# First attention: two heads on the array's row halves, from fp32r stacks turned octet by octet

**Trace summary.** One profiled execution on the slowest core, in us unless ns is written; L12 is line 12 of the kernel. 1 busy time (PEld: TensorE's weight loads), 2 busy tenths in 40 slices (PEclk: granted clock), 3 DMA queues, 4 the chain that ended last, 5 costly groups with the idle time before them and its releaser, 6 DMA issues. The chain is left out here.

```text
span 525.2 us, 9612 instructions; the slowest of 8 cores (518.0 to 525.2 us)
## 1 busy us (share of the span) xinstructions
PE 410.5 (78%) x3518; PEld 263.3 (50%) x3521; DVE 350.8 (67%) x1057; ACT 296.6 (56%) x575; POOL 177.9 (34%) x298
## 2 busy tenths in 40 slices
PE   0983968788998998988645785989999999974234
PEld 0571644444545545544424243867777777643013
DVE  3766867988889889773326777665555655643494
ACT  1456935988788788784015575354455444542364
POOL 7000086484483573023400251133344333301020
PEclk9975995999999999999767688899999999998556
DMA  8950455566810000000030000000000000000200
GB/s 188 316 166 0 84 143 52 57 81 153 188 14 2 2 2 1 2 2 1 1 106 6 1 1 0 1 1 2 1 1 2 1 1 2 1 1 16 35 0 30
DMA packets 65968, 21.85 MB, mean 42 GB/s; under 512 B 53939, under 2 KB 63562, under 8 KB 65922
## 3 DMA queue, kind: packets, MB, share of 16 engines
q1 hardware_dynamic: 64650, 19.77, 17.6%
q10 hardware_dynamic: 1272, 1.48, 1.2%
HBM read 17.76 MB, written 3.48 MB: 40 GB/s over the span
## 5 line engine op out<-in xcount | busy, mean ns | idle before, releaser
L1008 ACT ACTIVATE heads_e<-heads_psB 128x512 f32<-128x512 f32 (+3 forms) x160 | 85.8, 560 | 24.5 <-PE heads_psB L1179 22.8
L1970 ACT ACTIVATE attn_e<-attn_psS,attn_negm 128x709 f32<-128x709 f32 (+5 forms) x96 | 55.0, 582 | 66.7 <-DVE attn_negm L2014 66.7
L2014 DVE TENSOR_REDUCE attn_negm<-attn_psS 128x1 f32<-128x709 f32 (+5 forms) x96 | 48.8, 556 | 35.7 <-PE attn_psS L2107 35.7
L1179 PE MATMUL heads_psB<-heads_qT,heads_kT 98*128 98x197 bf16 (+2 forms) x320 | 56.5, 265 | 7.9 <-ACT heads_e L1008 7.8
L1060 DVE CUSTOM_DVE_ANT_0 heads_masked<-heads_psA,raw_mask 128x454 bf16<-128x454 f32 (+3 forms) x128 | 50.8, 424 | 13.6 <-PE heads_psA L1168 13.1
L1168 PE MATMUL heads_psA<-heads_kT,heads_qT 96*128 96x454 bf16 (+6 forms) x256 | 56.2, 303 | 1.5 <-ACT heads_qT L984 1.0
L1196 PE MATMUL heads_psO<-heads_e,heads_v 128*32 128x197 f32 (+5 forms) x640 | 50.1, 371 | 1.4 <-POOL heads_e L964 1.4
L1055 DVE TENSOR_REDUCE heads_mpart<-heads_psA 128x1 f32<-128x512 f32 x64 | 41.4, 652 | 3.2 <-PE heads_psA L1168 3.1
L964 POOL TENSOR_SCALAR_AFFINE_SELECT heads_e<-heads_e 128x512 f32<-128x512 f32 (+1 forms) x48 | 27.4, 610 | 39.9 <-ACT heads_e L1008 39.9
L1179 PEld LDWEIGHTS heads_psB<-heads_qT,heads_kT 98*128 98x128 bf16 x320 | 26.3, 98 | 26.9 <-ACT heads_qT L988 10.5
L1168 PEld LDWEIGHTS heads_psA<-heads_kT,heads_qT 96*128 96x128 bf16 (+1 forms) x256 | 19.9, 103 | 29.6 <-DVE heads_mpart L1055 13.5
(11 more groups left out here) (374 smaller groups left out, 992.1 us busy)
## 6 DMA issues: line engine op xcount, KB each, us to landing
front_w<-in_L_ffn_w SPq DMA_DIRECT2D x2, 1024.0 KB, 15.5
q_scratch<-qkv_o SPq DMA_DIRECT2D x6, 256.0 KB, 2.1
raw_raw<-q_scratch SPq DMA_DIRECT2D x32, 48.0 KB, 3.3
front_w<-in_L_ffn_w_gate SPq DMA_DIRECT2D x1, 1024.0 KB, 12.3
front_w<-in_L_ffn_w_up SPq DMA_DIRECT2D x1, 1024.0 KB, 16.3
front_w<-in_L_ffn_w_down SPq DMA_DIRECT2D x1, 1024.0 KB, 15.7
all_wc<-in_L_attn_Wc SPq DMA_DIRECT2D x1, 1024.0 KB, 15.4
all_wq<-in_L_attn_Wq SPq DMA_DIRECT2D x2, 512.0 KB, 17.7
```

The costliest lines, as they stand in the source:

```text
L1008: act.activation(e[:, s, r, B_AT[u]:B_AT[u] + B_COLS[u]], psB[:, (r + u) % 2, 0:B_COLS[u]], ACT.Exp, scale=HD ** -0.5).then_inc(s_exp, 1)
L1179: last = pe.matmul(psB[:, (r + u) % 2, at:at + cols], kT[:, s, j * P:(j + 1) * P], qT[:, r, q0:q0 + cols], start=True, stop=True)
L1970: act.activation(e[0:rows, s, hh, K_AT[j]:K_AT[j] + w], psS[0:rows, b0:b0 + w], ACT.Exp, bias=negm[0:rows, s, u:u + 1], accum_out=sums[0:r ...
L2014: dve.tensor_reduce(negm[0:rows, s, u:u + 1], psS[0:rows, b0:b0 + w], AX.X, ALU.max, negate=True).then_inc(s_max, 1)
```

**Starting point.**

| | us |
|---|---|
| median of 2 runs | 525.66 (525.58 to 525.75) |
| the profiled execution | 526.89, its slowest core's span 525.2 |
| spans of the 8 cores | 518.0 to 525.2, granted clock 0.889 to 0.907 |
| busy over the span | TensorE 410.5, VectorE 350.8, ScalarE 296.6, GpSimd 177.9 |
| busy from 165 to 200 us (35 us) | TensorE 32.41, VectorE 31.48, ScalarE 28.44, GpSimd 22.96; granted clock 1.00 |
| last projection matmul starts | 71.8 |
| first scores A start, first exponential starts, last one starts | 80.3, 89.4, 243.0 |
| granted clock from 75 to 80 and from 80 to 90 | 0.64 and 0.50 |
| last output of the head stage scaled | 253.2 |

**Task.**

```python
T, D = 709, 256            # 1 class + 196 patch + 512 text tokens
h = h + attn0(layernorm(h))
def attn0(x):              # 32 query heads, 8 key/value heads, head size 16
    qkv = x @ Wqkv
    q = qkv[..., :512].reshape(B, 32, T, 16)      # plain reshape: head h is a run of 709 rows of 16
    k = repeat(qkv[..., 512:640].reshape(B, 8, T, 16), 4)
    v = repeat(qkv[..., 640:].reshape(B, 8, T, 16), 2)
    aw = softmax(causal(q @ k.T / 4))
    aw = aw[:, even] - lam * aw[:, odd]           # pairs of heads are subtracted
    y = (aw @ v * (1 - LAMBDA_INIT)) @ Wproj
    return transpose_reshape(y) @ Wproj
h = h + ffn0(layernorm(h)); h = h + attn1(layernorm(h)); h = h + ffn1(layernorm(h))
```

**Patch.**

- Heads are handled in pairs. The two heads of a pair lie on partitions 0 to 49 and 64 to 113 of a stack: three blocks of 16 rows (two fp32r parts of q against two of k) and two rows of the maximum against ones. Their matmuls are issued alternately on the two halves of the array's rows.
- Stacks are made for eight heads at a time (an octet): GpSimd lines the rows up, TensorE turns them in fp32 (four groups of six transposes), ScalarE copies them out, the two parts are split off and go to DRAM and back into place. Octet 0 goes through this in the projection stage, octets 1 to 3 beside the head stage.
- The causal mask is added by TensorE into the scores A: four small bf16 matmuls for each diagonal block of a pair. VectorE then takes plain maxima over both heads with one instruction for each row tile, then one more over the two parts of a row, negated. PSUM: four banks A (two steps of two), two banks B (one for each head), one for the value products, one for all turns.
- The maxima's rows reach the stack by DMA instead of ScalarE's copy. Scores B lag ten steps (two pairs) behind A. The factor of the odd heads is multiplied into v.
- Filler matmuls run before and in the first ten steps. Second-attention loads are spread over the pairs, and those of its value and output weights move to the first feed-forward stage. The projection stage's output ring shrinks from six tiles to three.

```diff
-        eng.tensor_tensor(part(both, 0), x, zeros(5), ALU.add).then_inc(step, 1)
...
+    def turn(self, pe, o, n, out):
+        x, rows = ((self.uq, P), (self.lined_k, 2 * HD))[n // 2]
+        p0, p1 = ((0, 64), (64, RUNS + 1))[n % 2]
...
+        for c in range(RUN):
+            last = pe.transpose(to[:, :, c], x[p0:p1, c * rows:(c + 1) * rows], self.k.identf[p0:p1, p0:p1])
...
+    def split_k(self, eng, o):
+        eng.wait_ge(self.s_out, 4 * o + 4)
...
+        upper_part(eng, self.uk[:, :], self.fk[:, :]).then_inc(self.s_uk, 1)
...
+        rest_part(eng, self.rk[:, :], self.fk[:, :], self.uk[:, :]).then_inc(self.s_rk, 1)
+    def store_k(self, eng, o):
+        eng.wait_ge(self.s_rk, o + 1)
+        for n, part in enumerate((self.uk, self.rk)):
+            eng.dma_start(self.k_turned[o, n, :, :], part[:, :]).then_inc(self.s_sk[o], 16)
+    def stack_k(self, eng, o):
+        eng.wait_ge(self.s_sk[o], 32)
...
+                eng.dma_start(self.ks[row:row + HD, at:at + 2, :], self.k_turned[o, term, :, :].rearrange("(g d) n -> d g n", d=HD)).then_inc(self.s_lk[o], 16)
...
+LAG = 10
+PV_AT, O_COPY, O_TURN, O_OUT = (1, 2, 5, 6), (3, 7), (4, 8), (5, 9)
+OCTET_AT = (2, 5, 12, 15)          # of each 20 steps (four pairs), those that turn the next octet
...
             @block.gpsimd
             def _(pool):                      # projection stage
                 heads.constants(pool)
-                heads.split(pool, 0, heads.s_step)
+                pool.wait_ge(heads.s_const, 4)
+                heads.line_up(pool, 0)
+                heads.split_q(pool, 0)
...
+                for p in range(PAIRS0):       # head stage, SyncE
+                    sp.wait_ge(s_mT, p + 1)
+                    for half in range(2):
+                        sp.dma_start(qs[64 * half + 3 * HD:64 * half + 3 * HD + 2, p % (2 * OCT_PAIRS), :], mT[2 * half:2 * half + 2, p % 2, :]).then_inc(s_m[p % 2], 16)
+                    if p % OCT_PAIRS == 0 and o < OCTETS:
+                        front.store_q(sp, o)
+                    if p % OCT_PAIRS == 1 and o < OCTETS:
...
+                        front.stack_q(sp, o)
+                        front.store_k(sp, o)
+                        front.stack_k(sp, o)
...
-                                last = dve.tensor_tensor_reduce(masked[0:rows, M_AT[i]:M_AT[i] + cols], scores, mask[0:rows, end - cols:end], -1.0, far if k0 else 3e38,
-                                                                ALU.add, ALU.min, negm[0:rows, s, i:i + 1])
+                        last = dve.tensor_reduce(mpart[0:rows, p % 2, i, :, part:part + 1], psA[0:rows, 2 * (s % 2):2 * (s % 2) + 2, at:at + cols], AX.X, ALU.max)
...
+                        for h in range(2):    # scores A
+                            last = pe.matmul(psA[:, 2 * (s % 2) + h, at:at + cols], one_pass(qs[rows[h], slot, Q_AT[i]:Q_AT[i] + P]),
+                                             one_pass(ks[rows[h], key, k0:k0 + cols]), start=True, stop=d >= cols)
+                        if d < cols:
+                            for low in range(2):
+                                for h in range(2):
+                                    half = slice(64 * h, 64 * h + 64)
+                                    last = pe.matmul(psA[:, 2 * (s % 2) + h, at + d + 64 * low:at + cols], (k.ident if h == low else front.turned)[half, :],
+                                                     front.later[half, 0:cols - d - 64 * low], start=False, stop=low == 1)
...
+                    for n, (j, q0, cols, at) in enumerate(B_TILES[u]):
+                        for h in range(2):    # scores B
+                            if n == 0 and t >= 1:
+                                pe.wait_ge(s_exp, 2 * (t - 1) + h + 1)
+                            last = pe.matmul(psB[:, h, at:at + cols], one_pass(ks[rows[h], key, j * P:(j + 1) * P]), one_pass(qs[rows[h], slot, q0:q0 + cols]),
+                                             start=True, stop=True)
...
+                keep_running(psB[:, 0, :], 8)
...
+                for s in range(STEPS):
+                    g, off = group_step(s)
+                    if s < AU * PAIRS0:
+                        scores_a(s)
+                    if s < LAG:
+                        keep_running(psB[:, 0, :], 3)
+                    if off in O_TURN and g >= 0:
+                        turn_o(g, O_TURN.index(off))
+                    if 0 <= s - LAG < BU * PAIRS0:
+                        scores_b(s - LAG)
+                    if off in PV_AT and g >= 0:
+                        pv(g, PV_AT.index(off))
+                    if octet_turn(s):
+                        turn_octet(*octet_turn(s))
+                    if m_turn(s) is not None:
+                        turn_m(m_turn(s))
```

More of the change, by code:

```diff
@@ L159, with __init__ @@
 class RawHeads:
-    def __init__(self, k, ctx):
+    def __init__(self, k, ctx, used):
         k.stage = "raw_"
-        self.raw = k.sb(ctx, "raw", [P, GROUPS, NT, 6, HD], F32)
-        self.lam = k.sb(ctx, "lam", [P, 4, 128], F32)
[L166 to L184, removed]
-    def constants(self, pool):
[L188 to L191, removed]
@@ new lines, in __init__ @@
+        self.lam = k.sb(ctx, "lam", [P, 4, 128], F32)
+        self.turned = k.sb(ctx, "turned", [P, P], BF16)
+        self.later = k.sb(ctx, "later", [P, P], BF16)
+        self.ones = k.sb(ctx, "ones", [2, TP], F32)
+        sem = lambda n: k.sem(used, n)
+        self.s_raw, self.s_v = [[sem(f"{n}_loaded{o}") for o in range(OCTETS)] for n in ("qk", "v")]
+        self.s_lam, self.s_stored = sem("lam_loaded"), [sem(f"projections_stored{t}") for t in range(TILES)]
+        self.s_zero, self.s_const, self.s_one = sem("constants_zeroed"), sem("constants"), sem("one_rows")
@@ new lines, in load_v @@
+    def load_v(self, sp, o):
+        rows = self.k.vs.rearrange("t (c d) -> (t c) d", d=HD)
+        for g in range(2 * o, 2 * o + 2):
+            sp.dma_start(self.v[:, :, g * HD:(g + 1) * HD], rows[g * T:g * T + TP, :].rearrange("(c p) d -> p c d", p=P)).then_inc(self.s_v[o], 16)
+    def constants(self, pool):
+        pool.memset(self.raw[:, 0:QK_HEADS * RUN * HD], 0.0).then_inc(self.s_zero, 1)
+        pool.memset(self.ones[:, :], 1.0).then_inc(self.s_const, 1)
+        pool.memset(self.fk[:, (RUNS + 1) * RUN:], 0.0).then_inc(self.s_zero, 1)
+        pool.memset(self.turned[:, :], 0.0).then_inc(self.s_zero, 1)
+        pool.memset(self.later[:, :], 0.0).then_inc(self.s_zero, 1)
+        for half, base in ((0, P // 2), (1, -P // 2)):
+            pool.wait_ge(self.s_zero, 4 + half)
+            pool.affine_select(out=self.turned[:, :], in_=self.turned[:, :], compare_op=ALU.not_equal, fill=1.0, base=base,
+                               pattern=[[-1, P]], channel_multiplier=1).then_inc(self.s_const if half else self.s_zero, 1)
+        for half in range(2):
+            rows = self.later[64 * half:64 * half + 64, :]
+            pool.wait_ge(self.s_const, 2 + half)
+            pool.affine_select(out=rows, in_=rows, compare_op=ALU.is_ge, fill=NEG, base=0,
+                               pattern=[[-1, P]], channel_multiplier=1).then_inc(self.s_const, 1)
@@ new lines, in one_rows, with line_up @@
+    def one_rows(self, eng):
+        eng.wait_ge(self.s_const, 1)
+        for half in range(2):
+            eng.dma_start(self.ks[64 * half + 3 * HD:64 * half + 3 * HD + 2, :, :],
+                          self.ones[:, :].unsqueeze(1).to_broadcast([2, 4, TP])).then_inc(self.s_one, 16)
+    def line_up(self, eng, o):
+        eng.wait_ge(self.s_raw[o], 64)
+        if o:
+            eng.wait_ge(self.s_sq[o - 1], 32)
+            eng.wait_ge(self.s_turn, 4 * o)
+        for at, heads, to in ((8 * o, 8, self.uq), (32 + 2 * o, 2, self.lined_k)):
+            eng.tensor_copy(to[0:RUNS + 1, 0:RUN * heads * HD].rearrange("p (c h d) -> p h c d", c=RUN, h=heads),
+                            self.qk[0:RUNS + 1, at:at + heads, :].rearrange("p h (c d) -> p h c d", c=RUN)).then_inc(self.s_line, 1)
@@ L711, with group_step, m_turn, octet_turn @@
 DIAGONAL = [n for n, (j, q, _, _) in enumerate(PIECES) if q == j * P]
[L712 to L725, removed]
+PV_RUNS = ((0,), (1, 2, 3), (4, 5, 6), (7, 8, 9))
+LAG = 10
+PV_AT, O_COPY, O_TURN, O_OUT = (1, 2, 5, 6), (3, 7), (4, 8), (5, 9)
+STEPS = BU * PAIRS0 + LAG + O_OUT[1] + 1
+def group_step(s):
+    return divmod(s - LAG - 2 * BU, 2 * BU)
+def m_turn(s):
+    p, u = divmod(s - AU, AU)
+    return p if u == 1 and 0 <= p < PAIRS0 else None
+OCTET_AT = (2, 5, 12, 15)
+def octet_turn(s):
+    o, at = divmod(s, AU * OCT_PAIRS)
+    return (o + 1, OCTET_AT.index(at)) if o < OCTETS - 1 and at in OCTET_AT else None
 def stage_qkv(k, front):
@@ L765, in _ @@
             def _(sp):
+                heads.one_rows(sp)
                 for t in range(TILES):
@@ L769, in _ @@
                     rows = slice(t * P, (t + 1) * P)
[L770 to L779, removed]
```

(81 more changed lines are left out.)

612 lines of the change are left out of this document (281 added, 331 removed).

**After the run.** New time over old: 1.155, so slower.

The changed kernel takes 609.8 us (median of 11 runs), the kernel before 527.6 us in the same comparison: a ratio of 1.155, interval 1.151 to 1.159, so 82 us slower. The slowest core's span grows from 525.2 to 611.5 us, by 86.3 us.

What follows compares the result with a forecast made beforehand. TensorE bounds the head stage near 8 us a pair; with waits 8.4, 134 us for 16, plus 6 us of hand-overs and a start at 99 us. The stage ends at 249 instead of 254 us; with fill savings 519 us, range 505 to 536.

Steps and rivals of the forecast that it cites:

- the first exponential moves from 89 to about 99 us: Start of the head stage: first exponential at about 99 instead of 89 us, since ten steps of scores A come first.
- The ten steps of fill: Start of the head stage: ten steps of scores A come first, moving the first exponential from 89 to about 99 us.
- I take 8.4 us a pair: Head stage: 8.4 us per pair of heads against 9.63 before, 134 us for 16 pairs.
- the two heads run side by side: TensorE's score matmuls: two heads' 356 columns in 0.16 us, both score passes from about 4.2 to 2.8 us a pair.
- the work falls: Work per pair in the head stage: ScalarE about 7.3 us, VectorE about 7.5 us, TensorE near 8 us.
- the 1.05 ns a column plus 145 ns: VectorE's maxima over both heads: cost per instruction; 4,680 columns in eight instructions are 6.1 us.
- The mask matmuls: TensorE in scores A: 24 a pair, about 1.1 us, taking back part of the gain in the score passes.
- The hand-over of the octets: Later octets' keys turned late, split on GpSimd, sent through DRAM: three hand-overs of about 2 us each, 6 us.
- The rival: TensorE's in-order queue keeps a step at 2 us, late start stays: 538 us; slower by over 2% given 0.24.

**Why the prediction was wrong.**

**The outcome and its main cause.** 519 us was forecast (505 to 536), 609.8 us measured. The largest part is the start of the head stage: its first scores matmul (scores A, from which the row maxima are taken) came at 130.6 instead of 80.3 us, 50 of the 86 us by which the span grew. More than half of that is one detail of the octet loads. An octet is the eight heads whose queries and keys are turned and stacked together. Each load reads 118 rows, and the queries' load moved at 37 to 39 GB/s with a DMA share of 0.15 to 0.19 while SyncE's queue stood 8.3 to 10.0 us behind it. So the store of the first octet's stacks, ready at 88.3 us, was issued at 114.6. With the same loads issued as 112 and 6 rows the kernel took 581.4 instead of 609.8 us, and the first scores A started at 100.5 us.

The Trainium skill, "DMA: Bandwidth & Descriptors", section "Why a DMA increments its semaphore by 16 and not by 1", says that a copy is split over the largest number of engines up to 16 that divides the outermost size on both sides. By that rule 118 rows go over two engines and 112 over 16, and the trace agrees: a share of 0.15 at 37 GB/s in the one, issue of both parts in 0.9 us in the other.

**The step that failed first** was "the first exponential moves from 89 to about 99 us". It came at 157.7 us. The forecast counted ten steps of scores A and left out what precedes them: the load, line-up, turn, copy, split, store and reload of octet 0, in series, with loads and projection stores in the same queue. Even with the loads split, the q parts were ready at 75.0 us, their store was issued at 81.8, and store and reload ran until 100.5 us. The remaining 20 us of delay are that chain, by the trace; that an earlier store would win them was not tried.

**The ten steps of fill**, scores A that run before the first scores B (the second pass, which feeds the exponentials), were sized right on half of the cores. The forecast put 10 us more between the first scores A and the first exponential, about 19 instead of 9. It was 17.6 to 18.1 us on four cores, 21.9 on one and 27.1 on three, the slowest among them. On the slowest core TensorE's clock was at 0.5 (1.2 GHz) from 94.6 to 186.8 us, and the three fillers of each step (matmuls whose result is thrown away, there to raise the clock) took 1.46 us of 2.6. On the other five cores the clock was at 1.0 for part of the fill. Without the fillers, in a kernel whose loads and key hand-over had been mended, the fill took 14.7 to 14.9 us on all eight cores instead of 17.5 to 22.7. So they cost more than they gave.

**"I take 8.4 us a pair"** failed as well: pairs of heads, five steps each, took 10.3 us inside an octet, no less than the 10.0 us before. That the two heads run side by side was right: at full clock their two 384-column matmuls start 3 ns apart (at 313.05 us) and the next two 0.18 us later. Only the first ones after a wait for ScalarE do not, as each waits for its own head (the two of 512 columns at 310.87 us start 0.30 us apart). That the work falls was right too: VectorE's busy time over the span fell by 30 us and ScalarE's by 26 us, and one instruction over 1,024 columns took 1.22 us, as the 1.05 ns a column plus 145 ns gave. The step that failed is to turn less work into a shorter pair. One group's steps in the trace of after, scores B and value products (line 1330) on TensorE and the exponentials with ScalarE's idle time before them:

```profile
300.52 1.28 PE L1310 MATMUL heads_psB<-stacks_qs,stacks_ks 50*128 50x384 f32 x4
...
301.73 1.94 PE L1330 MATMUL heads_psO<-heads_e,heads_v 128*32 128x512 f32 x8
...
304.91 0.73 PE L1310 MATMUL heads_psB<-stacks_qs,stacks_ks 50*128 50x256 f32 x4
305.57 1.80 PE L1330 MATMUL heads_psO<-heads_e,heads_v 128*32 128x384 f32 x24
305.73 0.99 ACT L1151 ACTIVATE heads_e<-heads_psB 128x454 f32<-128x454 f32 x2 [0.71 <-PE heads_psB L1310]
...
307.90 0.50 PE L1310 MATMUL heads_psB<-stacks_qs,stacks_ks 50*128 50x198 f32 x6
...
308.50 1.01 ACT L1151 ACTIVATE heads_e<-heads_psB 128x466 f32<-128x466 f32 x2 [0.45 <-PE heads_psB L1310]
...
310.87 0.79 PE L1310 MATMUL heads_psB<-stacks_qs,stacks_ks 50*128 50x512 f32 x2 [0.49 <-ACT heads_e L1151]
...
311.59 1.22 PE L1330 MATMUL heads_psO<-heads_e,heads_v 128*32 128x198 f32 x24
...
313.05 0.41 PE L1310 MATMUL heads_psB<-stacks_qs,stacks_ks 50*128 50x384 f32 x4
```

The steps with value products, from scores B to scores B, are 4.39 us (300.52 to 304.91), 2.99 us (to 307.90), 2.18 us (310.87 to 313.05) and 1.98 us (to 315.03, just behind the rows shown); the two in the middle without them average 1.49 us. In the steps with value products the next scores B are queued behind them and scores A, and ScalarE waits; in some of the others TensorE waits for ScalarE. Each step takes the longer of the two chains, and the forecast had used a mean.

The clock is the other part, and the forecast had no term for it. The kernel before kept 1.0 from 90 to 254 us. The changed kernel fell to 0.5 for 6.8 us in each ten steps (two pairs), and the heaviest step stood in it:

```profile
300.52:304.91 4.39, 4.39 (x25) 2.10 (x26) 1.10 (x1) 2.16 (x4) 1.74 (x6) 0.50 0.00 0
```

The same step took 2.62 us at a clock of 1.0 (25 of 48 cases) in the kernel with extra matmuls in four of ten steps. With the steps before and behind it (1.51 against 1.22 us, 2.88 against 2.60 us) the low clock costs about 2.3 us in ten steps, 1.2 us a pair. This is an estimate from medians of two traces. By it, 1.2 of the 1.9 us by which a pair missed the forecast are the clock, and about 0.7 us are the uneven steps.

No kernel here won both. The extra matmuls held the clock in part and made the steps around them 1.4 us longer in ten: pairs inside an octet took 10.1 us in the mean, and 9.3 to 9.5 us in the last octet of five cores, once the clock was up. The value products spread over steps 1, 3, 5 and 7 gave 8.7 to 9.9 us where the clock stood near 1.0, and most were 10 to 16 us elsewhere; with extra matmuls on top to hold it they were 9.6 us and more, TensorE busy for 97%. The mask matmuls were not what counted: at full clock the four of a block take 0.10 us, so 0.6 us a pair where 1.1 was forecast, and without all 24 the exponentials' span did not fall (175.0 against 173.2 us on the same core). A second pair of banks for scores B, taken from scores A, gave 11.7 us: the wait moved to VectorE, so what the single bank costs stays open. The best pace seen, about 9.3 us, is 0.9 us above the forecast.

**The hand-over of the octets** was seen, but sized at 2 us each. The pair across one took 15.7 to 19.1 us instead of 10.3, which is 20 us in the three where 6 were forecast. TensorE stood 5.0 to 6.2 us for the next octet's stacks and 3.29 us for the maxima behind them on SyncE, and ran at 0.5 of its clock for 14 to 17 us around the stalls at 221 and 272 us. Turning and storing the keys earlier took 8 us off the changed kernel (one execution) and 0 to 3 us off the one with the loads split: the hand-overs became 3 us shorter each, and the pairs behind them longer.

The Trainium skill, "TensorE: Matmul & The Clock Gate", section "HAM oscillation — how this bites in real kernels", tells of a kernel whose waits for DMA made TensorE fall back to half rate again and again. The trace agrees at the hand-overs, where the clock was 0.5 after each stall; it also fell to 0.5 for 6.8 us in octets without a stall.

**The rival** named in the forecast, a step of 2 us and a late start at 538 us, was right in its first half: pairs did stay at 10 us. It had the first exponential only 10 us late, where it was 68.

**What to carry to other kernels.**

Look at the outermost size of every new DMA before its bytes: 118 rows moved at 37 GB/s and held up a shared queue for 10 us, 112 and 6 did not. When work is handed over through DRAM, add up the chain of issues and landings in its queue as a stage of its own. And when several engines pass banks around in fixed steps, forecast each step by its longest chain; less work on each engine need not shorten any of them. If the clock falls once in each round of steps, look which step stands in it: here it was the heaviest, 4.39 instead of 2.62 us.

**What the runs showed that was not expected.**

On the slowest core TensorE's granted clock stood at 0.5 for 92 us (94.6 to 186.8). The engine was idle until 122.8 us, but in the stretch from 132 to 156 us its records leave no gap, and more than half of the time (1.46 us of each 2.6 us step) are 512-column matmuls on all 128 rows. On five of the eight cores, with the same instructions, the clock was 1.0 for 10 to 17 us at that point. In the kernel before it was 1.0 from 90 to 254 us, with TensorE 93% busy from 107 to 243 us.

Extra matmuls in four of ten steps raised the mean clock from 0.79 to 0.81 up to 0.82 to 0.86 over the cores, and the heaviest step fell by 1.8 us where the clock held, yet the time stayed within 1%. They stand in the same queue, and what they cost in their own steps and at the hand-overs took back most of what the clock gave.
